# The scores of the coming turn: one block on TensorE in place of two

**Profiler page.** One profiled execution on the slowest core, in us unless ns is written; L12 is line 12 of the kernel. 1 busy time (PEld: TensorE's weight loads), 2 busy tenths in 40 slices (PEclk: granted clock), 3 DMA queues, 4 the chain that ended last, 5 costly groups with the idle time before them and its releaser, 6 DMA issues. The chain is left out here.

```text
span 1600.6 us, 27599 instructions
## 1 busy us (share of the span) xinstructions
PE 1528.0 (95%) x9557; PEld 1311.3 (82%) x9557; DVE 1055.5 (66%) x2076; ACT 930.6 (58%) x1732; POOL 426.5 (27%) x463
## 2 busy tenths in 40 slices
PE   5999879999999999999999999998999999999997
PEld 3666679788888888888888888887989889889887
DVE  3899989656757567575675756757556655655653
ACT  4888856556656565565655656554454555545543
POOL 2699968200001000010000100002233333333331
PEclk9999989999999999999999999998899999999998
DMA  9000000000000000000000000000000000000000
GB/s 307 11 1 0 0 1 0 1 1 1 1 0 0 0 0 0 0 0 0 0 0 0 0 0 0 1 0 1 14 14 20 20 13 20 20 13 20 20 13 27
DMA packets 23083, 21.59 MB, mean 13 GB/s; under 512 B 3328, under 2 KB 22144, under 8 KB 23040
## 3 DMA queue, kind: packets, MB, share of 16 engines
q1 hardware_dynamic: 23040, 21.05, 4.1%
HBM read 12.66 MB, written 8.39 MB: 13 GB/s over the span
## 5 line engine op out<-in xcount | busy, mean ns | idle before, releaser
L198 POOL TENSOR_TENSOR l_ve<-l_mv,eps 128x4 f32<-128x4 f32 x32 | 16.0, 500 | 778.5 <-DVE l_mv L190 778.5
L1484 POOL TENSOR_TENSOR l_logit<-l_logit,l_top 128x512 f32<-128x512 f32 x128 | 130.6, 1042 | 302.0 <-DVE l_top L1531 302.0
L1163 DVE TENSOR_TENSOR l_aT_lo<-l_pT,l_aT_hi 128x512 fp32r<-128x512 f32 x94 | 63.6, 690 | 123.9 <-ACT l_aT_hi L1078 123.9
L1461 ACT ACTIVATE l_probT<-l_pT 128x512 f32<-128x512 f32 x128 | 73.3, 598 | 120.3 <-PE l_pT L1367 120.2
L1378 PE MATMUL l_pJ<-v_aug,l_probT 128*128 128x33 f32 x1024 | 122.8, 276 | 0.0
L1378 PEld LDWEIGHTS l_pJ<-v_aug,l_probT 128*128 128x128 f32 x1024 | 122.7, 196 | 0.0
L1548 DVE SCALAR_TENSOR_TENSOR l_oT_lo<-l_pT,bv,l_oT_hi 128x256 fp32r<-128x256 f32 x64 | 28.0, 479 | 137.3 <-ACT l_oT_hi L1445 137.3
L1171 DVE TENSOR_TENSOR l_d<-l_hv,l_hT 128x1024 f32<-128x1024 f32 x48 | 58.9, 1227 | 75.3 <-ACT l_hv L1086 74.8
L1086 ACT ACTIVATE l_hv<-l_pH,bh 128x512 f32<-128x512 f32 x96 | 66.2, 690 | 68.7 <-PE l_pH L945 68.7
L1092 ACT ACTIVATE l_hT_hi<-l_hT 128x512 fp32r<-128x512 f32 x64 | 39.6, 633 | 103.3 <-DVE l_hT L1179 103.3
L985 PEld LDWEIGHTS l_pT<-adjT,l_nat 128*128 128x128 f32 x752 | 90.1, 192 | 5.3 <-issue 2.7
(11 more groups left out here) (252 smaller groups left out, 4617.7 us busy)
## 6 DMA issues: line engine op xcount, KB each, us to landing
x_stream<-in_x SPq DMA_DIRECT2D x16, 512.0 KB, 8.5
out<-x_stream SPq DMA_DIRECT2D x32, 256.0 KB, 2.1
l_raw_w<-in_L_gnn_w_w SPq DMA_DIRECT2D x3, 512.0 KB, 8.6
l_raw_u<-in_L_gnn_u_w SPq DMA_DIRECT2D x2, 256.0 KB, 8.9
a_bc<-in_L_gnn_a SPq DMA_DIRECT2D x1, 256.0 KB, 4.4
W<-in_L_gnn_W SPq DMA_DIRECT2D x1, 256.0 KB, 5.4
l_L_gnn_Wq<-in_L_gnn_Wq SPq DMA_DIRECT2D x1, 256.0 KB, 8.8
l_L_gnn_Wk<-in_L_gnn_Wk SPq DMA_DIRECT2D x1, 256.0 KB, 8.4
```

What stands on the lines that cost most here:

```text
L1163: dve.tensor_tensor(aT[1][:, k, :], pT[k][:], aT[0][:, k, :].bitcast(F32), ALU.subtract).then_inc(a_lo_ready, 1)
L1461: act.activation(probT[:, r, :], pT[r % 2][:], ACT.Copy).then_inc(probT_ready, 1)
L1484: pool.tensor_tensor(logit[:, r], logit[:, r], bcast(top[:, r], N), ALU.subtract).then_inc(shifted, 1)
```

**Timings so far.**

| what | before |
|---|---|
| time, median of 3 runs | 1602.9 us (1602.16 to 1604.1) |
| span of the profiled execution | 1600.6 us |
| its TensorE matmuls (PE) | 1528.0 us busy, 95% |
| its TensorE weight loads (PEld) | 1311.3 us busy, 82% |
| its VectorE (DVE) | 1055.5 us busy, 66% |
| its ScalarE (ACT) | 930.6 us busy, 58% |
| PE in the stretch from 1300 to 1400 us | 96.60 us busy, granted clock 1.00 |
| DVE in that stretch | 61.70 us busy |

**Computes.**

```python
h = jnp.maximum(_layernorm(x, axis=-1), 0.0)
q = (h @ Wq + bq).reshape(b, n, H, HD)
k = (h @ Wk + bk).reshape(b, n, H, HD)
v = (h @ Wv + bv).reshape(b, n, H, HD)
scores = jnp.einsum('bqhd,bkhd->bhqk', q, k) / jnp.sqrt(jnp.float32(HD))
scores = scores + (1.0 - adj)[None, None, :, :] * -1000000000.0
attn = jax.nn.softmax(scores, axis=-1)
out = jnp.einsum('bhqk,bkhd->bqhd', attn, v).reshape(b, n, d)
x = x + (out @ Wo + bo)
```

**Change tried.**

`scores` now does all four `r` in one call, first `r` 0 and 1, then 2 and 3, and the call stands where the first half stood, ahead of `project_outputs`. The second half no longer stands between the transposes of `r` 1 and those of `r` 2 and 3. The waits for queries and keys are done in even calls alone; the wait for the mask of the turn before stays with each half.

```diff
-            def scores(g, e, first):
+            def scores(g, e):
                 U = 2 * g + e
-                pe.wait_ge(qT_ready, g * C + C)
-                pe.wait_ge(kT_ready, g * C + C)
-                need(pe, masked, (U - 1) * HR + first + 2)
-
-                for b in range(UB):
-                    for k in range(C):
-                        for r in (first, first + 1):
...
+                if e == 0:
+                    pe.wait_ge(qT_ready, g * C + C)
+                    pe.wait_ge(kT_ready, g * C + C)
+                for first in (0, 2):
+                    need(pe, masked, (U - 1) * HR + first + 2)
+                    for b in range(UB):
+                        for k in range(C):
+                            for r in (first, first + 1):
...
                 probabilities(g, e, (0,))

                 if nxt:
-                    scores(*nxt, 0)
+                    scores(*nxt)
                 if e == 0:
                     pe.wait_ge(v_taken, g * 2 + 2)
                 if later:
                     project_outputs(U - 1)
-                probabilities(g, e, (1,))
-                if nxt:
-                    scores(*nxt, 2)
-                probabilities(g, e, (2, 3))
+                probabilities(g, e, (1, 2, 3))
                 attend(g, e, 0)
```

More of the change, by code:

```diff
@@ L1317, in values @@
                 last.then_inc(v_ready, 1)
-            def scores(g, e, first):
+            def scores(g, e):
                 U = 2 * g + e
-                pe.wait_ge(qT_ready, g * C + C)
-                pe.wait_ge(kT_ready, g * C + C)
-                need(pe, masked, (U - 1) * HR + first + 2)
-                for b in range(UB):
-                    for k in range(C):
-                        for r in (first, first + 1):
[L1330 to L1335, removed]
+                if e == 0:
[6 more added lines that the diff above has]
+                            for r in (first, first + 1):
+                                cols = slice((e * UB + b) * N, (e * UB + b) * N + N)
+                                at = (b * C + k) * N
+                                last = pe.matmul(pS[r][:, at:at + N], qT[r * HD:r * HD + HD, k, cols],
+                                                 kT[r * HD:r * HD + HD, k, cols], start=True, stop=True)
+                                if b * C + k == UB * C - 1:
+                                    last.then_inc(s_ready, 1)
             def turn_outputs(U):
@@ L1414, in turn @@
                         values(g + 1, 1)
-            scores(0, 0, 0)
-            scores(0, 0, 2)
+            scores(0, 0)
             over_turns(pe, turn)
```

**Forecast.** TensorE's stream was taken to set the pace in the last layer, VectorE's at the even turn's queries. 15 odd turns at 0.15 us are 2.3 us, even turns almost nothing: 1602.9 - 2.2 is 1600.7 us, range 1597.0 to 1603.2.

**After the run.** Change in run time: +0.33%.

The kernel became slower: 1608.66 us as the median of 5 runs (1603.78 to 1609.83), against 1602.9 us before (1600.45 to 1604.1 with the runs made beside it). The ratio is 1.0033, with a 95% interval of 1.0019 to 1.0046. The profiled execution after has a span of 1608.0 us against 1600.6 us, 7.4 us more.

What follows compares the result with a forecast made beforehand.

Steps and rivals of the forecast that it cites:

- the one on the even turn: Even turn, ahead of the queries: TensorE cannot get ahead of VectorE's stream, so the gain counts as nothing to 0.1 us.
- the odd turn's gain: Odd turn of the last layer: about 0.15 us gained, not 0.7; 15 such turns give 2.3 us.
- the second block of scores: Odd turn, ahead of the output projection: 0.97 us plus 0.12 us to the next load, so the projection begins 0.55 later.
- The new wait ahead of the transposes of `r` 3: Odd turn: with no scores hiding ScalarE's copy of `r` 1, a wait of about half a microsecond opens.
- The way named in which the time could end slower: ScalarE's copy releases TensorE after some 0.4 us: 30 turns lose 0.15 us each, 1607.4 us; chance of slower 0.08.

**Why the prediction was wrong.**

The forecast was no change within 0.2%, at 1600.7 us with a range up to 1603.2 us; the measured 1608.66 us is slower, by 0.33% (0.19% to 0.46%).

**The main cause.** In the last layer, the changed order lets TensorE arrive earlier at the queries of each even turn, where VectorE still makes the low half of the tokens. TensorE then stands idle 0.63 us there, and in 10 of 13 groups of the profiled execution its granted clock falls from 1.00 to 0.50 (from 2.4 to 1.2 GHz) while it does the queries: their matmuls take 0.63 us instead of 0.39, and a group of two turns takes 30.77 us instead of 29.19. Before the change a group took 29.80 us at full clock. So three groups gained 0.61 us and ten lost 0.97 us, 7.9 us in all, and the whole span grew by 7.4 us. With five useless transposes put into that idle stretch and all of the change kept, the clock stayed at 1.00 in all 13 groups and the kernel took 1588.43 us, against 1600.86 us for the kernel before on the same chip; 8.2 us of this lie in the groups. The new order by itself is thus a gain, and the clock turns it into a loss.

**The step that failed** is the one on the even turn, which was to gain nothing and lose nothing: "TensorE cannot get ahead of VectorE's unbroken stream there, so I count nothing to 0.1 us". The first half holds: with the change in even turns alone, a group without a fall took 29.75 us against 29.80. The second half does not. Time that TensorE gains ahead of a wait comes back as idle time, and idle time of this engine was counted as free. It cost 1.58 us in each group in which the clock fell. With the change in even turns alone, the kernel took 1607.35 us against 1600.86 us.

**The size of the odd turn's gain** was off too, the other way. The forecast was 0.15 us; a group without a fall gained 0.61 us, and with the change in odd turns alone, where TensorE reached the queries with only 0.15 us idle on its weight loads, a group took 29.20 to 29.27 us against 29.80 and the kernel 1594.35 us against 1600.86. The term that was mis-sized is the second block of scores: it was put in at 0.97 us, its length alone, and 0.12 us to the next load, so that the output projection would begin 0.55 us later. But the weight loads of the two blocks back to back need 1.54 us and not 1.94, and the projection began 0.14 us later; with the 0.41 us between them the odd turn gains 0.56 us by the forecast's own sum, near the measured 0.61. The two blocks overlap: from 0.5 to 0.8 us behind the first load, 12 loads start, against 6 when the first block stood alone. They use different rows of the array, 0 to 63 for the first pair of `r` and 64 to 127 for the second. The Trainium skill, in TensorEngine Tiling (Array Packing), section Key Properties, says that tiles operate independently and that different ones can load weights and multiply in parallel; the 12 loads agree, though no run tells the rows apart from another reason.

**What was right.** The new wait ahead of the transposes of `r` 3 came as forecast, 0.55 us on the weight loads against "about half a microsecond". The way named in which the time could end slower, a release from ScalarE's copy to TensorE of some 0.4 us and not 0.1, was not the cause: the copy ended at 1383.47 us and the loads of `r` 3 began at 1383.58, 0.11 us behind it, and the wait stayed, 9.9 us in all, in the kernel with the five transposes, which was faster than the kernel before.

**What stays open.** Not every idle stretch brings a fall. At 0.38 us none was seen, neither in the changed kernel with two transposes as filler (1585.24 us against 1600.21) nor in the kernel before with VectorE delayed (1606.95 us against 1600.86). At 0.63 us the clock fell in 10 of 13 groups, and with the change in even turns alone in 7 of 13. In the kernel before, with VectorE delayed so long that the stretch was 1.50 us, it was 4 of 13. The length of the stretch alone does not say which group falls, and the runs don't show what else does. Nor was a stretch of 0.63 us tried in the old order of the scores.

**What to carry to other kernels.**

When TensorE is made faster ahead of a wait that another engine ends, ask how long it will stand idle there, and look at the granted clock behind that spot: the same work may come back at half speed, and a busy TensorE will not show it. Compare the time of one period of the loop with the clock of that period before the total is judged; here that split one slower total into a gain of 0.61 us and a loss of 1.58 us a group. If the wait can't be moved, a few useless matmuls in it can decide whether the change pays: here five of them took the changed kernel from 1.0033 to 0.9918 of the kernel before. Or make the change only in the turn that has no such wait, which gave 0.9960 here.

**What the hardware showed that was not expected.**

The granted clock fell with idle stretches of 0.63 us in a stream that was otherwise about 95% busy, and in this execution it fell again in every group once it had begun (10 in a row). With the change in even turns alone, and the same stretches, groups with and without a fall were mixed. The clock did not fall at the moment of idleness: the first matmuls of the queries still ran at 0.39 us, and the slow ones began about 0.8 us later. The Trainium skill, in TensorE: Matmul & The Clock Gate, section "A second HAM failure mode: psum-queue depth-cycling", tells of a kernel in which "the PE micro-idles between MM groups frequently enough that HAM oscillates" between the two levels of the clock (MM is a matmul, and HAM is the page's name for the unit that sets TensorE's clock); this trace agrees in kind, with one idle stretch of 0.63 us and one fall in a group of 30.77 us.

In the kernel with the longer delay, VectorE's addition of 128x192 elements took 1.20 us, while the larger one of 128x320 elements took 0.48 us in the kernel that had it alone. GpSimd was at work on 128x512 elements beside both, and the rows show one of the two engines paying each time. Where the larger addition took 0.48 us, GpSimd's instruction beside it took 1.39 us in place of 1.04. Where that addition took 1.38 us, in the last group of the same kernel, GpSimd's took its 1.04 us. The addition of 128x192 elements began while such an instruction of 1.39 us was under way and ended 0.2 us behind its end. So the two engines seem to take turns here; no run was made to test it.
